# Self-attention of a fused Perceiver layer: two tiles projected together as three fp32r terms, scores ahead of the projection

## The diff under test

A step now takes one group of the projection (r % 2) for the two heads r // 2 and for two tiles, 256 tokens, at once: 8 pairs of tiles with 8 steps each, again 64 steps. The projections of queries, keys and values use the three fp32r products of the feed-forward part; the weights are split during the last tile of the cross-attention (POOL rounds, DVE subtracts), and the normalised rows of the next pair are split by ACT and POOL during steps 1 and 3. The scores of step r - 2 stand ahead of the projection, the transposes are those of r - 3, the values' product that of r - 4, the output projection that of r - 5. On ACT the exponential stands ahead of the laying-out of the keys, which is done for two tiles every second step. The scores have one PSUM bank in place of two. Buffers are laid out anew.

```diff
 TensorE
-                if cur:
-                    project(0)
-                if (q and cur) or (not q and prev):
-                    pe.wait_ge(keys_masked, u)
-                    pe.wait_ge(srope_added, 2 * u)
-                    at_least(pe, smasked, u - 2)
+                if alive(r, 2, cur, prev):
+                    wm, a = item(r, 2)
+                    pe.wait_ge(keys_masked, 4 * u + (r - 2) // 2 + 1)
+                    pe.wait_ge(srope_added, 8 * u + (r - 2) // 2 * 2 + 2)
+                    at_least(pe, smasked, n - 2)
                     for b in range(BT):
...
                     last.then_inc(sscore_done, 1)
                 if cur:
-                    project(1)
+                    if r == 0:
+                        pe.wait_ge(u_lo, u + 1)
...
+                    at_least(pe, srope_mul, n - 1)
+                    if r in (3, 5):
+                        pe.wait_ge(v_evac, 2 * u + (r - 1) // 2)
+                    for c in range(CH - g):
+                        cols = slice(c * P, (c + 1) * P)
+                        last = product(QS[g][:, c * FT:(c + 1) * FT],
+                                       [(WQ[0][:, kc, r, cols], WQ[1][:, kc, r, cols]) if c < 2
+                                        else (WKS[0][:, kc, w], WKS[1][:, kc, w]) for kc in range(KD)],
+                                       [(hU[par][:, 0, kc], hU[par][:, 1, kc]) for kc in range(KD)])
+                    last.then_inc(sqk_done, 1)
+                if alive(r, 3, cur, prev):
+                    pe.wait_ge(sweights_ready, n - 2)
...
-                if q == 2 and cur:
-                    for kc in range(KD):
-                        last = nc.tensor.matmul(VPS, hs[:, kc], WV[:, kc], start=kc == 0, stop=kc == KD - 1)
-                    last.then_inc(v_done, 1)
+                if r in (2, 4) and cur:
+                    pe.wait_ge(srope_mul, n)
+                    rows = slice((r // 2 - 1) * P, r // 2 * P)
+                    product(VPS, [(hU[par][:, 0, kc, rows], hU[par][:, 1, kc, rows]) for kc in range(KD)],
+                            [(WVS[0][:, kc], WVS[1][:, kc]) for kc in range(KD)]).then_inc(v_done, 1)
 VectorE, in its new order within a step
+                if softmax:
+                    dve.wait_ge(sscore_done, n - 1)
+                    nc.vector.scalar_tensor_tensor(scores, SCS...)          # mask
+                    nc.vector.reduce_max(smax[:, g], scores, AX.X)
+                if cur:
+                    dve.wait_ge(sqk_done, n + 1)
+                    nc.vector.tensor_tensor(x1, q, cos.to_broadcast(full), ALU.mult)
+                if cur:
+                    nc.vector.tensor_tensor(x2[0:64], q[64:128], sin[0:64].to_broadcast(half), ALU.mult)
+                if alive(r, 3, cur, prev):
+                    dve.wait_ge(strans_done, n - 2)
+                    ...                                                     # two copies into bd
+                if g:
+                    last_products()                                         # x2[64:128], srope_mul
+                if softmax:
+                    dve.wait_ge(sexp_done, n - 1)
+                    nc.vector.reduce_sum(ssum[:, g], scores, AX.X)
+                    nc.vector.reciprocal(srcp[:, g], ssum[:, g])
+                if not g:
+                    last_products()
 ScalarE: bd copies (r - 3), copies of the values' product (r - 4), then
+                if alive(r, 2, cur, prev):
+                    act.wait_ge(sshifted, n - 1)
+                    nc.scalar.activation(sm[:, g], sm[:, g], ACT.Exp).then_inc(sexp_done, 1)
+                if cur and g:
+                    act.wait_ge(srope_added, n)
+                    at_least(act, sscore_done, n - 3)
+                    keys = rk[:, w % 2].rearrange("p (a t) -> p a t", a=2)
+                    for k in range(2):
+                        nc.scalar.mul(kz[:, w % 2, k, :, k * P:(k + 1) * P], keys, EVEN[:, k:k + 1])
+                        ...                                                 # two copies of 32 rows
+                    last.then_inc(keys_masked, 1)
 GpSimd: subtract; in odd steps add (256 tokens); scale; in even steps add
```

More of the change, by code:

```diff
@@ L34 @@
 SG = 8
+LAG = 5
 SC_PAIRS = 16
@@ L65, in perceiver @@
     with ctx:
[L66 to L70, removed]
+        WORDS, ARENA = 53200, 37840
+        W0, W1, U0 = 9840, 18032, 34672
+        regions = {}
+        for start, end, kinds in ((0, W0, "f"), (W0, W1, "fr"), (W1, U0, "f"), (U0, ARENA, "fr"), (ARENA, WORDS, "fr")):
+            if kinds == "fr":
+                with nc.sbuf_tensor(f"rounded{start}", [P, end - start], F32R) as t:
+                    regions[start, F32R] = end, t
+            regions[start, F32] = end, ctx.enter_context(nc.sbuf_tensor(f"words{start}", [P, end - start], F32))
         ps = ctx.enter_context(nc.psum_tensor("ps", [P, 8, 512], F32))
@@ L88, in words, with place, rplace @@
             return n
+        def place(start, *shape, kind=F32):
+            for (first, k), (end, t) in regions.items():
+                if k == kind and first <= start < end:
+                    assert start + count(shape) <= end, (start, shape)
+                    return shaped(t[:, start - first:start - first + count(shape)], shape)
+        def rplace(start, *shape):
+            return place(start, *shape, kind=F32R)
         def carve(*shape):
             start = top[0]
-            top[0] += words(shape)
+            top[0] += count(shape)
             assert top[0] <= ARENA, top[0]
[L95 to L109, removed]
+            return place(start, *shape)
         ident = carve(P)
@@ L187, in perceiver @@
         srcp = carve(2, 8)
-        bd = carve(2, 4, BT * 64)
-        ctxT = shaped(arena[:, top[0]:top[0] + XP * P], (XP, P))
+        top[0] = max(top[0], raw0 + 2 * PAIR + 2 * (LC + 2) * 128 + BT * (LC + 2) * 64 + 1072)
+        ctxT = place(top[0], XP, P)
         ctxS = carve(2, 4, P)
         rF = [rF0, carve(2, HC * P)]
+        assert o0 == W1 and top[0] <= U0, (o0, top[0])
+        u0 = top[0] = U0
         sil = carve(2, FT)
         hid = carve(2, FT)
[L197 to L201, removed]
+        bd = carve(2, 4, BT * 64)
+        WD = rplace(ARENA, 2, HC, D)
+        WGU = rplace(ARENA + 4096, 2, KD, 2, HC * P)
+        hF = rplace(ARENA + 12288, 2, KD, 2 * FT)
+        hT = rplace(ARENA + 14336, 2, 2, FT)
+        WQ = [rplace(ARENA, KD, SG, 2 * P), rplace(a0, KD, SG, 2 * P)]
+        WKS = [rplace(ARENA + 12288, KD, SU, P), rplace(wk0, KD, SU, P)]
+        WVS = [rplace(ARENA + 13312, KD, 512), rplace(wv0, KD, 512)]
+        hU = [rplace(ARENA + 14336, 2, KD, FT), rplace(u0, 2, KD, FT)]
         def QB(i):
@@ L347, in s_tiles @@
                 x_step(NT, p, False, False, True, 0)
-            step(0, 0, True, False)
+            step(0, 0, True, False, 0)
             for p in range(2, 4):
                 x_step(NT, p, False, False, True, 0)
[L351 to L357, removed]
-        def f_tiles(eng, s_step, step):
[L362 to L366, removed]
+            for r in range(1, 2 * SU):
+                step(0, r, True, False, 0)
+            with eng.Fori(0, NF // 2 - 1) as h:
+                for par in (1, 0):
+                    for r in range(2 * SU):
+                        step(2 * h + 2 - par, r, True, True, par)
+            for r in range(2 * SU):
+                step(NF - 1, r, True, True, 1)
+        def f_tiles(eng, s_step, step):
+            s_step(NF, 0, False, True, 0)
+            for j in range(2):
+                s_step(NF, j + 1, False, True, 0)
+                step(0, j, True, False, True, False)
+            for r in range(3, LAG):
+                s_step(NF, r, False, True, 0)
             for j in range(2, HC):
@@ L376, in f_tiles, with item, alive, w_raw @@
                 step(NF, j, False, True, False, False)
+        def item(r, lag):
+            return (r - lag) % 8 // 2, (r - lag) % 2
+        def alive(r, lag, cur, prev):
+            return (r >= lag and cur) or (r < lag and prev)
+        def w_raw(k):
+            return (WK, WV)[k] if k < 2 else WQS[:, :, 2 * k - 4:2 * k - 2]
+        def w_part(half, k):
+            return (WKS, WVS)[k][half] if k < 2 else WQ[half][:, :, 2 * k - 4:2 * k - 2]
         @block.sync
@@ L482, in step, with split_lo @@
                     rope_rows(slot, slot % 2, 4 * t + p // 2 + 1)
+                if is_tile(t, NT - 1) and p in (0, 1, 4, 5, 6, 7):
+                    if p == 4:
+                        pool.wait_ge(ld_s, 16)
+                    k = p if p < 2 else p - 2
+                    nc.gpsimd.tensor_copy(w_part(0, k), w_raw(k)).then_inc(w_hi, 1)
+            def split_lo(u, par):
+                pool.wait_ge(u_hi, u + 1)
+                nc.gpsimd.tensor_tensor(hU[par][:, 1], hnT[:, :, bass.ds(u * FT, FT)], hU[par][:, 0],
+                                        ALU.subtract).then_inc(u_lo, 1)
             for p in range(XP - 1):
@@ L511, in add, with s_step @@
```

(193 more changed lines are left out.)

169 lines of the change are left out of this document (62 added, 107 removed).

## The program it belongs to

```python
x = x + _L0_xattn_ref(_layernorm(x), ctx_512, ...)
x = x + _L0_attn_ref(_layernorm(x), q_w, kr_w, down_w, upk_w, upv_w, o_w)
x = x + _L0_ffn_ref(_layernorm(x), w_gate, w_up, w_down)

# _L0_attn_ref: 32 query heads, 8 key/value heads of 64, 32 tokens a sequence
q = (h @ q_w.T).reshape(b, s, NH, HD).transpose(0, 2, 1, 3)
q = q * cos + _rotate_half(q) * sin
c_kv = h @ down_w.T
k = scattered(rope(h @ kr_w.T), c_kv @ upk_w.T)      # half of each key's dims is rotated
v = (c_kv @ upv_w.T).reshape(b, s, NKV, HD).transpose(0, 2, 1, 3)
scores = where(causal, q @ repeat(k, 4).T / sqrt(HD), lowest)
out = softmax(scores) @ repeat(v, 4)
return out.transpose(0, 2, 1, 3).reshape(b, s, NH * HD) @ o_w.T
```

## Baseline

| what | us |
|---|---|
| time, median of 3 runs (lowest, highest) | 1281.28 (1279.54, 1282.72) |
| the profiled execution's own time | 1279.98 |
| its span | 1278.2 |
| PE busy in it | 1211.3 |
| DVE busy | 925.0 |
| ACT busy | 586.9 |
| POOL busy | 600.1 |

### One profiled run, no edit

How to read it: one execution, slowest core, us unless ns; L and a number is a source line. 1 busy time by engine, 2 the same in 40 slices (tenths; PEclk the granted TensorE clock), 3 DMA queues, 4 the chain that set the end, 5 groups by cost and what they waited for, 6 DMA issues and landing times.

```text
span 1278.2 us, 32325 instructions
## 1 busy us (share of the span) xinstructions
PE 1211.3 (95%) x10624; PEld 998.0 (78%) x10624; DVE 925.0 (72%) x2246; ACT 586.9 (46%) x1921; POOL 600.1 (47%) x838
## 2 busy tenths in 40 slices
PE   7999999999999999999978999999999999799998
PEld 6878888788787888888756777777777777589998
DVE  5477778778777878777657777777777777867764
ACT  3444444444444444444535555555555555632221
POOL 0265666665566666566534444444444444312221
PEclk9999999999999999999999999999999999999999
DMA  8322121121111112112420000000000000000000
GB/s 326 113 67 61 58 67 50 50 66 50 52 64 62 55 50 64 52 50 66 149 99 1 0 0 0 0 0 0 0 0 0 0 0 1 34 1 18 17 16 17
DMA packets 26504, 56.75 MB, mean 44 GB/s; under 512 B 3136, under 2 KB 7616, under 8 KB 24768
## 3 DMA queue, kind: packets, MB, share of 16 engines
q1 hardware_dynamic: 26432, 55.96, 13.0%
HBM read 53.86 MB, written 2.10 MB: 44 GB/s over the span
## 4 chain that ended last, share of the span: by engine, by line
PE 23%; DVE 9%; ACT 8%; issue 6%; POOL 3%; DVEq 1%; ACTq 0%
PE ps L717 4%; PE ps L718 4%; PE ps L719 4%; ACT arena L655 3%; PE ps L903 3%; PE ps L943 3%; PE ps L969 3%; ACT arena L659 2%; PE ps L958 2%; POOL arena L513 2%; DVE arena L1190 2%; ACT arena L663 2%; DVE arena L1189 2%; DVE arena L1242 2%; DVE arena L1230 1%
## 5 line engine op out<-in xcount | busy, mean ns | idle before, releaser
L464 POOL TENSOR_TENSOR arena<-arena 128x384 f32<-128x384 f32 x128 | 130.9, 1023 | 225.1 <-DVE arena L1139 225.1
L779 PEld LDWEIGHTS ps<-arena 128*128 128x128 f32 x1536 | 182.8, 192 | 42.6 <-issue 32.9
L572 ACT ACTIVATE arena<-ps,arena 128x257 f32<-128x257 f32 x256 | 119.4, 472 | 209.2 <-DVE arena L1122 209.2
L779 PE MATMUL ps<-arena 128*128 (+1 forms) x1536 | 209.1, 284 | 0.0
L903 PE MATMUL ps<-arena 128*128 (+1 forms) x1280 | 170.1, 280 | 0.1
L903 PEld LDWEIGHTS ps<-arena 128*128 128x128 f32 x1280 | 157.2, 191 | 8.7 <-issue 0.8
L969 PE MATMUL ps<-arena 128*128 128x256 f32 x512 | 127.1, 390 | 0.0
L969 PEld LDWEIGHTS ps<-arena 128*128 128x128 f32 x512 | 93.9, 191 | 36.2 <-issue 25.3
L648 ACT COPY arena<-ps 128x256 f32<-128x256 f32 x128 | 41.4, 375 | 155.9 <-PE ps L943 155.9
L717 PE MATMUL ps<-rarena 128*128 128x256 f32 x384 | 110.6, 288 | 0.5 <-DVE rarena L1298 0.5
L1134 DVE TENSOR_TENSOR arena<-ps,arena 128x384 f32<-128x384 f32 x128 | 70.8, 553 | 55.2 <-PE ps L779 54.7
(11 more groups left out here) (109 smaller groups left out, 2772.2 us busy)
## 6 DMA issues: line engine op xcount, KB each, us to landing
arena<-in_kvT SPq DMA_DIRECT2D x64, 257.0 KB, 2.7
arena<-in_kvn SPq DMA_DIRECT2D x64, 256.0 KB, 2.9
arena<-in_pairs SPq DMA_DIRECT2D x8, 1024.0 KB, 6.8
arena<-in_x SPq DMA_DIRECT2D x2, 1024.0 KB, 9.8
arena<-in_qS SPq DMA_DIRECT2D x1, 2048.0 KB, 8.7
arena<-in_gu SPq DMA_DIRECT2D x2, 1024.0 KB, 10.5
arena<-in_oS SPq DMA_DIRECT2D x1, 2048.0 KB, 8.0
out<-arena SPq DMA_DIRECT2D x8, 256.0 KB, 2.1
```

Source lines behind the costliest of these rows:

```text
L464: nc.gpsimd.tensor_tensor(m1[:, i], m1[:, i], m2[:, i], ALU.add).then_inc(rope_added, 1)
L572: nc.scalar.activation(at[:, i, e], SC(t, p)[:, e], ACT.Exp, bias=nmax[:, i, e:e + 1], accum_out=rsum[:, i, e:e + 1]).then_inc(exp_done, 1)
L779: last = nc.tensor.matmul(QB(i)[:, cols], A[:, kc, p, cols], hnT[:, kc, tok], start=kc == 0, stop=kc == KD - 1)
```

## A guess before measuring

64 self-attention steps of 7.14 us, bounded by nearly full PE and a ring of short operations, fall to 6.75 us: 25 us saved, less about 2 us for weight splitting and fill, gives 1258 us, between 1234 and 1280.

## On the chip

The edit cost 1.6% of the run time.

The changed kernel takes 1301.18 us (median of 4 runs, 1299.11 to 1302.14) against 1280.53 us of the kernel before beside it: a ratio of 1.0157, interval 1.0137 to 1.0176. It is slower by 1.6%; the forecast was 1258 us.

The account below looks back on a forecast made before the run.

Parts of the forecast that it names:

- The fp32r products and the joint rotary pass save work: Self-attention steps: fp32r projection saves 0.7 us a step, values' projection falls 0.50 to 0.36 us, rotary saves 0.4 us of DVE.
- about 6 us: Self-attention step: the time PE (TensorE) alone would come down to, from 7.14 us; not expected to be reached in full.
- TensorE idles over 1 us in every two steps, and a step takes 6.75 us: Self-attention: each second step's scores await 4.6 us of rotary products, copies and addition, against 3.2 us of other PE work.
- Splitting the weights and the longer fill cost 2 us: Self-attention stage: splitting weights and the longer fill take about 2 us off the 25 us saved.
- The way to the other side: Two-tile key layout on ACT waits behind copies and exponential, delaying each second step's scores: 7.3 us, about 1294 us; slower overall 0.13.

## Looking back

### Why the prediction was wrong

The changed kernel took 1301.2 us where 1258 was forecast and the kernel before took 1280.5. The main cause of the measured outcome: in every second step of the self-attention the scores wait about 1.9 us for the additions and the key layout of the step just before, and since the change wrote them ahead of the projection, a projection of about 2.1 us that was ready waited with them. Moving only the scores of these steps behind the projection brought the changed kernel from 1301.2 to 1229.9 us, and doing the same only in the other steps left it at 1301.2 us. So the rest of the change is worth about 50 us, and this one place in the order costs about 71 us. An estimate from the two traces comes to the same: 32 waits shorter by 1.7 us make 55 us, eight falls of TensorE's clock (below) at 1.5 us make 12 us, and the stage's first mask (VectorE's first operation on scores) comes 4.4 us earlier.

- *The fp32r products and the joint rotary pass save work.* Right. The products started 0.12 us apart, the 512-column rotary products took 0.69 us against an estimate of 0.71, and the additions 1.27 us against 1.3. With the scores behind the projection in every step, eight steps take 49.35 us (6.2 us each) against 57.35 us before, near the "about 6 us" forecast for TensorE alone.
- *TensorE idles over 1 us in every two steps, and a step takes 6.75 us.* This is the step of the argument that failed: the wait was foreseen, but the chain that sets it was cut short. The forecast added up rotary products, copies and additions to 4.6 us, set 3.2 us of other work of TensorE against them, and left the key layout out of the sum. (The parts that it names, with two copies of 0.43 us, add up to 4.3 us; the trace after has 4.34 us, from 847.26 to 851.60.) The key layout ended 0.44 us behind the additions, and the scores began 5.0 us after the first rotary product, so TensorE idled 1.9 us a pair of steps where the forecast's own figures give 1.4. A step took 7.27 us. With the four late copies of the key layout left out, the wait was 1.3 us, the clock did not fall in the steady part, and eight steps took 54.20 us, against 54 in the forecast. Of the 4.1 us that eight steps of the changed kernel took beyond it, by estimate 2.0 us are longer waits, 1.5 us the clock, and 0.6 us are left for TensorE's other work. Over the stage 4.1 us in eight steps make 33 us. (The projection of the values, which the forecast spread evenly, shows in the pairs: 13.4 and 13.5 us without it, 14.8 us with it, 16.5 us with it and the fall of the clock.)
- *The clock.* Left out of the sum. The granted clock had been 1.00 in this stage, and with the waits it fell to the lower level once in eight steps, for a loss of about 1.5 us each time (9.0 against 7.5 us for like steps), some 12 us of the 33. In the kernels with the waits filled, or shortened to 1.3 us, there was no fall in the steady part.
- *Splitting the weights and the longer fill cost 2 us.* Mis-sized: the first mask came 14.0 us later than before. Without the six subtractions on VectorE it came 8.6 us earlier, the first product started where it had before the change (at 652.6 us), and the kernel took 1293.3 us. They stand between reductions that the last tile of the cross-attention waits for. The other 5.4 us are a longer fill: the first scores now need two whole steps, and part of the fill ran at the lower clock; no run tells these two apart. The 33 us of the steps and the 12 us of the entry, less 1.7 us by which the part behind the stage became shorter, make up the 43 us between 1258 and 1301 us.
- *The way to the other side, a key layout that comes late, with 7.3 us a step and 1294 us.* The nearest to what happened: the key layout did end the wait, and a step took 7.27 us. But about 0.2 us of that is the clock, which this way did not have either, so the size is in part luck. And the layout was only the last of two: without its four copies the kernel took 1267.7 us, and 1.3 us of wait a pair remained, now for the additions. The rest of the way from 1294 to 1301 us is the entry. The forecast summed what stood in the wait; it did not ask what ready work stood behind the waiting instruction, and that was worth 71 us.

### What to carry to other kernels

On an engine that takes its instructions in order, an instruction whose inputs come last belongs behind the work that is already ready. Go through each wait in the planned order, ask what ready work stands directly behind it, and exchange the two if nothing downstream needs the waiting one first; here that was worth 5.5% of the kernel. When a faster operation is forecast, follow the chain of the other engines to the last thing that the waiting instruction needs, here the key layout behind the additions, and price the entry where operands are prepared on engines that are still in use.

### What the runs showed of the hardware that was not expected

TensorE fell to the lower clock though no pause in the steady part of the changed kernel was longer than 2.1 us: with pauses of 1.9 us in each pair of steps one fall came every 58 us from 750 to 1000 us, always in the same step of the eight. With the pauses shortened to about 1.3 us a pair by the shorter key layout, or filled by moving the scores, the granted clock was 1.00 from 700 to 1000 us. In the kernel with the scores moved in the odd steps alone, whose pauses are as long (38.8 us in 300 us), falls came in other steps too: the windows from 940 to 950 and from 950 to 960 us both have a granted clock of 0.83. What decides on the step stays open; no run isolated it.
